# Reordering the first loads, the gate stage and the last sub-blocks of a layer, with two roundings moved to GpSimd

### Which function is being tuned?

```python
def attn(x, wq, bq, wu, bu):                 # 16 heads of 8, keys = values = queries
    q = jnp.einsum('bse,oe->bso', x, wq) + bq
    qh = q.reshape(16, b, s, 8)
    attn = softmax(jnp.einsum('hbqd,hbkd->hbqk', qh, qh) / sqrt(128))
    out = jnp.einsum('hbqk,hbkd->hbqd', attn, qh).reshape(b, s, 128)
    return jnp.einsum('bse,oe->bso', out, wu) + bu

def ffn(x, ...):                             # weights are -1, 0, 1, with a scale per output
    h = silu(tlin(x, w1, s1)) * tlin(x, w2, s2)      # 128 -> 512
    h = gelu(tlin(h, h1, t1)); h = gelu(tlin(h, h2, t2))  # 512 -> 512, exact gelu
    return tlin(h, w3, s3)                           # 512 -> 128

xn = layernorm(x)                            # x: (32, 256, 128) float32
return x + attn(xn, ...) + ffn(xn, ...)
```

### Which lines change?

- Loads: the first 1,024 columns of weights and the first small constants (scales, identity) are issued from ScalarE's queue, weights first, behind its first table load; SyncE waits for the first half of x, then issues the second section of weights ahead of the remaining constants.
- First weights: ScalarE rounds its half ahead of the first tile's high part, GpSimd rounds the other half between the two powers; a gate unit makes its two high products before its two low ones and waits for the low part only there.
- Gated tensor: GpSimd rounds pieces 0 and 1 (piece 1 in the middle of the second section of weights) in place of ScalarE, which rounds 2 and 3 after units 4 and 5.
- Sixth gate: VectorE makes it before the low parts 2 and 3; the q projections and what follows them stand one hidden product later.
- Tail: the last group of weighted values comes directly after the one before it, and the flips and projections of sub-blocks 6 and 7 after both.

```diff
@@ -151,10 +151,9 @@
 
             sp.dma_start(x_nat[:, 0], x[0]).then_inc(sem["x_loaded0"], 16)
             sp.dma_start(x_nat[:, 1], x[1]).then_inc(sem["x_loaded1"], 16)
-            sp.dma_start(mem["small"][:, 0:SMALL_A], io["small"][:, 0:SMALL_A]).then_inc(sem["small_a_loaded"], 16)
-            load_raw(0)
+            sp.wait_ge(sem["x_loaded0"], 16)
+            load_raw(1)
             sp.dma_start(mem["small"][:, SMALL_A:SMALL], io["small"][:, SMALL_A:SMALL]).then_inc(sem["small_b_loaded"], 16)
-            load_raw(1)
             sp.dma_start(y_sum[:], io["xT"]).then_inc(sem["xT_loaded"], 16)
             load_raw(2)
             load_raw(3)
@@ -170,7 +169,8 @@
             pool.memset(mem["minus_half"][:], -0.5).then_inc(sem["const_set"], 1)
             pool.memset(v_aug[:], 1.0).then_inc(sem["ones_set"], 1)
             pool.wait_ge(sem["const_set"], 1)
-            for u in range(TILES):
+
+            def power(u):
                 pool.wait_ge(sem["var_ready"], u + 1)
                 nc.gpsimd.tensor_tensor(mem["rstd"][:, u], mem["var_eps"][:, u], mem["minus_half"][:], ALU.pow).then_inc(sem["rstd_ready"], 1)
 
@@ -184,6 +184,8 @@
                 first, end = SECTIONS[n]
                 pool.wait_ge(sem[f"raw_loaded{n}"], 16)
                 for at in range(first, end, HID):
+                    if n == 1 and at == first + 2 * HID:
+                        gated_high(1)
                     nc.gpsimd.tensor_copy(w_hi[:, at:at + HID], raw[:, at:at + HID]).then_inc(sem["w_rounded"], 1)
 
 
@@ -204,12 +206,19 @@
                 nc.gpsimd.tensor_tensor(parts[:, :, 1], q_full[:, u].rearrange("p s (j d) -> p (s j) d", d=HD), parts[:, :, 0].bitcast(F32),
                                         ALU.subtract).then_inc(sem["q_low_done"], 1)
 
+            def gated_high(k):
+                pool.wait_ge(sem["gated"], k + 1)
+                nc.gpsimd.tensor_copy(up_hi[:, k // KB, k % KB], hf[:, k]).then_inc(sem["gated_high_pool"], 1)
+
             def gated_low(k):
-                pool.wait_ge(sem["gated_high_done"], k + 1)
+                pool.wait_ge(sem["gated_high_pool"], k + 1)
                 high, low = up_hi[:, k // KB, k % KB], up_lo[:, k // KB, k % KB]
                 nc.gpsimd.tensor_tensor(low, hf[:, k], high.bitcast(F32), ALU.subtract).then_inc(sem["gated_low_pool"], 1)
 
+            power(0)
             round_gate_weights()
+            power(1)
+            gated_high(0)
             round_weights(1)
             gated_low(0)
             gated_low(1)
@@ -268,7 +277,7 @@
 
 
             def gated_low(k):
-                dve.wait_ge(sem["gated_high_done"], k + 1)
+                dve.wait_ge(sem["gated_high_done"], k - 1)
                 high, low = up_hi[:, k // KB, k % KB], up_lo[:, k // KB, k % KB]
                 nc.vector.tensor_tensor(low, hf[:, k], high.bitcast(F32), ALU.subtract).then_inc(sem["gated_low_done"], 1)
 
@@ -398,24 +407,23 @@
                 gate(k)
                 if k == 0:
                     xn_low(1)
-                if k == 4:
+                if k == 5:
                     gated_low(2)
-                if k == 5:
                     gated_low(3)
             for k in range(KB, UNITS):
                 gated_low(k)
             for n in range(2 * UNITS):
-                if n == 1:
+                if n == 2:
                     add_bias_q(0)
-                if n == 2:
+                if n == 3:
                     add_bias_q(1)
-                if n == 3:
+                if n == 4:
                     judge_weights(0)
-                if n == 4:
+                if n == 5:
                     turn(0)
-                if n == 5:
+                if n == 6:
                     judge_weights(1)
-                if n == 6:
+                if n == 7:
                     turn(1)
                 if n == 8:
                     judge_weights(3)
@@ -437,14 +445,19 @@
             add_feed_forward(0)
             turn(3)
             add_feed_forward(1)
-            for s in range(SUBS):
+            for s in range(SUBS - 2):
                 turn_outputs(s)
-                if s + 2 < SUBS:
-                    values_out(s + 2)
+                values_out(s + 2)
                 features_out(s)
                 if s + RING < SUBS:
                     turn(s + RING)
                 add_attention(s)
+            turn_outputs(SUBS - 2)
+            turn_outputs(SUBS - 1)
+            features_out(SUBS - 2)
+            features_out(SUBS - 1)
+            add_attention(SUBS - 2)
+            add_attention(SUBS - 1)
             general["vector"](dve)
 
 
@@ -519,13 +532,15 @@
 
             act.wait_ge(sem["ones_ready"], 1)
             load_table(ACT.Silu)
+            act.dma_start(raw[:, W1:H1], io["weights"][:, W1:H1]).then_inc(sem["raw_loaded0"], 16)
+            act.dma_start(mem["small"][:, 0:SMALL_A], io["small"][:, 0:SMALL_A]).then_inc(sem["small_a_loaded"], 16)
+            round_silu_weights()
             xn_high(0)
-            round_silu_weights()
             for k in range(UNITS):
                 silu(k)
                 if k == 0:
                     xn_high(1)
-                if 2 <= k < 2 + KB:
+                if KB <= k < 2 + KB:
                     gated_high(k - 2)
             act.wait_ge(sem["tables_loaded"], 1)
             load_table(ACT.Gelu)
@@ -585,11 +600,12 @@
                     pe.wait_ge(sem["gate_rounded"], 1)
                 if b == 0:
                     pe.wait_ge(sem["xn_hi_done"], u + 1)
-                    pe.wait_ge(sem["xn_lo_done"], u + 1)
                 if k >= UP_SLOTS:
                     pe.wait_ge(sem["gated"], k - UP_SLOTS + 1)
-                for half, at in enumerate((W1, W2)):
-                    for n, a in enumerate((xn_hi, xn_lo)):
+                for n, a in enumerate((xn_hi, xn_lo)):
+                    if b == 0 and n == 1:
+                        pe.wait_ge(sem["xn_lo_done"], u + 1)
+                    for half, at in enumerate((W1, W2)):
                         last = nc.tensor.matmul(up_slot(k)[:, half], w_hi[:, at + b * P:at + (b + 1) * P], a[:, u], start=(n == 0), stop=(n == 1))
                 last.then_inc(sem["up_done"], 1)
 
@@ -756,10 +772,10 @@
                 if h == 1 and 2 <= s < SUBS - 1:
                     project(s - 2)
             weighted_values(GROUPS - 2)
+            weighted_values(GROUPS - 1)
             flip_outputs(SUBS - 2)
+            flip_outputs(SUBS - 1)
             project(SUBS - 2)
-            weighted_values(GROUPS - 1)
-            flip_outputs(SUBS - 1)
             project(SUBS - 1)
             general["tensor"](pe)
 
...
```

More of the change, by code:

```diff
@@ L987 @@
         "q_product q_added q_high_done q_low_done turned moved0 moved1 moved2 moved3 ones_set squared largest_done largest_flipped peak_done peak_spread shift_ready "
-        "weights_judged up_done silu_done gated gated_high_done gated_low_done gated_low_pool hidden_done gelu_done high_done last_high_done low_done down_done ff_added "
+        "weights_judged up_done silu_done gated gated_high_done gated_high_pool gated_low_done gated_low_pool hidden_done gelu_done high_done last_high_done low_done down_done ff_added "
         "v_done v_out scores_done exp_done pv_done o_turned o_inverted o_normed o_flipped o_copied projected attention_added "
```

### Where does the old version spend its time?

One profiled execution on the slowest core, in us unless ns is written; L12 is line 12 of the kernel. 1 busy time (PEld: TensorE's weight loads), 2 busy tenths in 40 slices (PEclk: granted clock), 3 DMA queues, 4 the chain that ended last, 5 costly groups with the idle time before them and its releaser, 6 DMA issues.

```text
span 100.7 us, 1774 instructions; the slowest of 8 cores (98.1 to 100.7 us)
## 1 busy us (share of the span) xinstructions
PE 86.6 (86%) x664; PEld 59.7 (59%) x664; DVE 64.0 (64%) x141; ACT 69.5 (69%) x93; POOL 19.8 (20%) x30
## 2 busy tenths in 40 slices
PE   4959899897999999999999899899999969996310
PEld 3726677585888888787866564465555536643010
DVE  2457597987796996695354971576968752645510
ACT  5004389999869577577355999999999969980000
POOL 4044179940059970000000000000000000000000
PEclk9999999999999999999999999999999999999975
DMA  2899995000000405000000055005052352010010
GB/s 85 140 300 306 293 358 195 0 0 7 0 0 3 184 24 208 0 3 0 7 0 0 0 208 208 0 7 208 0 208 88 126 214 99 7 50 8 26 34 5
DMA packets 3692, 9.09 MB, mean 90 GB/s; under 512 B 352, under 2 KB 1248, under 8 KB 3424
## 3 DMA queue, kind: packets, MB, share of 16 engines
q1 hardware_dynamic: 3680, 8.94, 26.6%
HBM read 4.22 MB, written 0.52 MB: 47 GB/s over the span
## 4 chain that ended last, share of the span: by engine, by line
PE 59%; DVE 12%; DMA 10%; ACT 7%; issue 5%; POOL 2%; SPq 0%; DVEq 0%
PE bank L617 30%; PE bank L696 10%; DMA rows<-in_x 5%; DMA mid_hi<-rows 5%; PE bank L678 5%; PE bank L664 4%; ACT probs L517 3%; PE bank L710 3%; DVE hf L266 3%; ACT probs L481 2%; PE bank L632 2%; PE bank L577 2%; PE bank L703 2%; DVE o_tok L357 1%; ACT L455 1%
## 5 line engine op out<-in xcount | busy, mean ns | idle before, releaser
L517 ACT ACTIVATE probs<-bank,shift 128x1024 f32<-128x1024 f32 x32 | 32.9, 1119 | 1.1 <-PE bank L678 0.8
L696 PE MATMUL bank<-probs,v_aug 128*32 128x256 f32 x256 | 16.9, 384 | 0.4
L499 ACT ACTIVATE bank<-bank,small 128x512 f32<-128x512 f32 x16 | 10.6, 660 | 9.6 <-PE bank L617 9.6
L617 PE MATMUL bank<-up_hi,w_hi 128*128 128x512 f32 x32 | 12.9, 402 | 0.3 <-DVE hf L266 0.3
L617 PE MATMUL bank<-mid_hi,w_hi 128*128 128x512 f32 x32 | 13.0, 406 | 0.0
L617 PE MATMUL bank<-mid_lo,w_hi 128*128 128x512 f32 x32 | 12.6, 395 | 0.0
L617 PE MATMUL bank<-up_lo,w_hi 128*128 128x512 f32 x32 | 12.6, 394 | 0.0
L696 PEld LDWEIGHTS bank<-probs,v_aug 128*32 128x32 f32 x256 | 7.1, 109 | 5.3 <-issue 1.1
L285 DVE TENSOR_TENSOR up_lo<-bank,up_hi 128x512 fp32r<-128x512 f32 x8 | 5.5, 690 | 5.5 <-ACT up_hi L508 5.5
L357 DVE STREAM_TRANSPOSE o_tok<-bank 128x512 f32<-128x512 f32 x8 | 5.7, 710 | 3.8 <-PE bank L696 3.8
L560 PE MATMUL bank<-mid_lo 128*128 128x512 f32 x20 | 6.5, 485 | 1.5 <-DVE mid_lo L227 1.5
(11 more groups left out here) (82 smaller groups left out, 142.3 us busy)
## 6 DMA issues: line engine op xcount, KB each, us to landing
raw<-in_weights SPq DMA_DIRECT2D x2, 1024.0 KB, 11.7
mid_hi<-rows SPq DMA_DIRECT2D x4, 512.0 KB, 3.1
xn_hi<-rows SPq DMA_DIRECT2D x2, 512.0 KB, 2.9
xn_lo<-rows SPq DMA_DIRECT2D x2, 512.0 KB, 2.9
rows<-in_x SPq DMA_DIRECT2D x2, 256.0 KB, 4.2
raw<-in_weights SPq DMA_DIRECT2D x1, 512.0 KB, 5.9
y_sum<-in_xT SPq DMA_DIRECT2D x1, 512.0 KB, 10.8
out_T<-y_sum SPq DMA_DIRECT2D x3, 128.0 KB, 2.8
```

The costliest lines, as they stand in the source:

```text
L499: nc.scalar.activation(hidden_bank(n), hidden_bank(n), ACT.Gelu, scale=scales[:, (2 + layer) * KB + b:(2 + layer) * KB + b + 1]).then_inc( ...
L517: nc.scalar.activation(probs[:, n % E_RING, half].rearrange("p g m -> p (g m)"), score_slot(2 * n + half).rearrange("p g n -> p (g n)"), A ...
L617: last = nc.tensor.matmul(hidden_bank(n), w_hi[:, at + i * HID:at + i * HID + P], h[:, u, i], start=(i == 0 and part == 0), stop=(i == KB ...
L696: last = nc.tensor.matmul(out, v_aug[:, s % 2, h, c, g], probs[:, n % E_RING, g // 2, g % 2, c * POS:(c + 1) * POS], start=(c == 0), stop= ...
```

### How long did it take before?

| | us |
|---|---|
| median of 3 runs (lowest, highest) | 101.76 (101.41, 102.32) |
| the profiled execution | 102.46 |
| its span on the slowest core (all cores 98.1 to 100.7) | 100.7 |
| TensorE busy | 86.6 |
| ScalarE busy | 69.5 |
| VectorE busy | 64.0 |
| GpSimd busy | 19.8 |

### What was expected?

It took first weights' arrival and rounding, ScalarE and VectorE behind TensorE in the gate stage, and an end chain through TensorE and VectorE as bounds: 101.76 - 1.3 (front) - 1.7 (tail) = 98.8 us, range 97.4 to 100.2.

### Faster or slower?

Change in run time: -1.0%.

The changed kernel took 101.38 us (median of 14 runs) against 101.88 us for the kernel before (median of 14) in the same comparison. The ratio, 0.990 with a 95% interval of 0.986 to 0.994, leaves out slow executions (one die at a lower clock, or over 1.5% above the fastest of the same kernel), which are seven of the changed kernel's 14, the profiled one among them; the median of its other seven is 100.86 us. A gain of 1% stands where 3% were forecast. In those seven the median core has a span of 97.55 us, but the slowest of the eight, which sets the time, one of 99.1 us (medians); in seven runs of the kernel before on one chip these were 99.0 and 99.6.

The account below looks back on a forecast made before the run.

Parts of the forecast that it names:

- the tail: End of the kernel: last weighted values, held only by order, run directly behind those before and end 1.7 us earlier.
- the front: First weights to exponentials: 0.7 - 0.4 + 0.7 = 1.0, plus 0.3 for input that lands sooner, 1.3 us gained.
- input that lands sooner: Start of the gate stage: first unit ends about 0.8 us earlier, of which TensorE keeps about 0.3.
- the strongest way to a slower kernel: Small constants behind 512 KB of weights land near 12: front loses 4.3 us, about 103.0 us; slower by over 1%: 0.04.
- 0.7 - 0.4 + 0.7 = 1.0: Sixth gate 0.7 us earlier, less 0.4 for VectorE's two low parts, plus about 0.7 idle before the q projection.
- the casts done before the input was rounded at 9.36: First gate unit: weights cast early, so its high products start at about 9.45, where the first had started at 10.58.
- the rival: Follow-up theory: VectorE's two low parts between sixth and seventh gate cost what the front gained; no chance given.

### Why was the prediction wrong?

The forecast was 98.8 us, made of 1.7 us from the tail and 1.3 us from the front; 101.38 us was measured against 101.88 us before, and the ratio came to 0.990 where 0.971 was forecast (98.8 of 101.76). The step that failed is the sum of the front: it counted 0.3 us for input that lands sooner, and nothing for TensorE's clock. No input landed sooner, the small constants landed later, and behind that wait TensorE's clock was halved on some cores.

The main cause of the missing gain is that TensorE falls to half clock on some of the eight cores at the start, and the slowest core sets the time. The first work of TensorE are the flips, transposes of the normalised input, which need the identity among the small constants; 14 warm-up products, whose results nobody uses, stand ahead of them, and six behind. The change issues the first 512 KB of weights on a second queue, beside x and the small constants; the constants then land at 8.6 to 9.8 us, where the flips had started at 6.7 to 7.7; TensorE, done with its 14 warm-up products, idles 0.8 to 3.0 us, and in the profiled execution three cores dropped to a granted clock of 0.50 (1.2 GHz) behind that wait. Their six products behind the flips took 2.6 to 2.9 instead of 1.6 us, and their first gate product started at 12.0 to 12.8 us instead of 10.5 to 11.4 on the others. With 20 warm-up products in place of 14 and the constants still late (flips at 7.9 to 8.9), no core fell in the profiled execution, the span of the slowest core went from 99.1 to 97.5 us and that of the median core only from 97.55 to 97.05 (medians), and the changed kernel took 99.30 us, 0.979 of the time before (0.971 to 0.986), against 0.990 (0.986 to 0.994) with 14: by the middle values 0.011 of the missing 0.019. The same 20 products in the kernel before, whose constants come in time, made it no faster, 1.005 (1.002 to 1.009). Nor do the somewhat earlier flips explain the gain: with the constants alone put back on SyncE's queue and 14 products, the flips came at 8.05 to 8.88, and three cores fell in an execution of 101.46 us. Only one execution of each kernel was traced; of the others there is the mean clock of each core. In five of the seven executions behind the 0.990, cores with spans of 98.4 to 99.2 us had a mean clock of 0.962 to 0.966, in all four with 20 products no core was below 0.977. That fits, and no more: the mean also holds the half clock after the last work, and a core of the kernel before has 0.966 without a fall at the start.

Point by point:

- The tail was right. The forecast was 1.7 us from running the last weighted values directly behind the others; the tail alone in the kernel before gave 0.982 (0.975 to 0.989), which is 1.8 us of 101.5.
- The late constants were named in the forecast as the strongest way to a slower kernel, at a price of 4.3 us, and given little weight. They happened, at a smaller price: the loads of the change alone in the kernel before cost 1.7% (1.013 to 1.020). Of the two reasons that the forecast gave, that the constants stand behind the weights in one queue and that transfers share the engines, the first was not it: with the constants put back on SyncE's queue, right behind x, and the weights left on ScalarE's, the flips still started at 8.05 to 8.88. With both back on SyncE's queue, constants first, they started at 6.90 to 7.59, and the kernel took 99.01 us, 0.979 (0.977 to 0.981). So the 512 KB issued from ScalarE's queue hold up the constants. Whether the second queue does it or the earlier issue that it allows (at 1.57 us, ahead of the constants, and not at 2.11 behind them) was not separated. The Trainium skill (DMA: Bandwidth & Descriptors, "Issuing engines are not separate DMA queues") states that transfers run on the same 16 DMA engines and interleave, whichever engine starts them. This case agrees: the constants, 73 KB, took 6.6 to 7.8 us from issue to landing beside the 512 KB, and 3.9 to 5.1 us in the kernel before. The weights themselves, issued 0.54 us sooner, landed at 8.0 to 9.4 us, no sooner than before (7.9 to 8.9).
- The forecast read the weight-load row of the flips, which names the constants as what ended its 1.74 us of idle time at 7.68, as a sign that the flips had waited for them before the change already. The matmul row of the same flips names VectorE's normalised rows, and the view of transfers (last number: us from issue to landing) has the constants landed 5.1 us after their issue at 1.65, at about 6.75. There had been 0.9 us of slack on that core, which the new queue used up.

```profile
small<-in_small SPq DMA_DIRECT2D x1, 73.0 KB, 5.1
...
7.71 1.01 PE L566 MATMUL bank<-small,rows 128*128 128x128 f32 x4 [1.33 <-DVE rows L247]
```

- TensorE's clock was missing from the sum altogether. The row that would have shown the danger was there: warm-up products that end between 6.4 and 7.6 us before flips at 6.7 to 7.7. On most cores they bridge the wait for the input with nothing to spare; later input leaves TensorE idle. The Trainium skill describes the two levels (TensorE: Matmul & The Clock Gate, Part 1): the clock follows how busy the engine has lately been. The trace agrees as to the levels, 0.50 on three of the cores that had idled and 1.00 on the others.
- The front fell short even without the clock. With the loads back, all the rest of the front brought the ratio from 0.982 (tail alone) to 0.979, about 0.3 us and within the intervals, not 1.3. Behind the flips the reordering did work: from the first flip to the flip of the largest norm, in the middle of the hidden stage, the five cores at full clock took 33.0 to 33.1 us, against 34.1 to 34.2 with the loads alone, 1.1 us less. But on these cores the flips started 1.2 to 1.9 us later than in the kernel before, so that they reached that point at 41.65 to 42.60 us by the timeline, and at 41.54 to 42.50 before: the loads took back what the order gave. From the first gate product to that point a core took 31.1 us after (10.51 to 41.65) and 31.9 before (9.77 to 41.67): 0.76 us, where 0.7 - 0.4 + 0.7 = 1.0 was forecast. With the loads back the flips are in time, but the first gate product still came no earlier (9.2 to 10.8 us against 9.6 to 10.6 before): the weights landed as late as 9.5 us, and ScalarE, which now rounds them first, began the high part of the input only at 10.04 on that core, where the forecast had the casts done before the input was rounded at 9.36.
- That VectorE's two low parts between the sixth and seventh gate ate the gain was the rival. With 20 warm-up products, moving them back changed 0.979 to 0.981, within both intervals: no.

What stays open: which cores fall to half clock. An idle time of 2.95 us left one core at full clock and one of 1.92 us did not, so its length alone does not decide it. When the warm-up products ended may count too: in the changed kernel, with the constants back and with the low parts in their old places, the six cores that fell at the start had ended them at 6.75 to 7.44 us and idled 1.91 to 2.35, while six others that idled 1.99 to 2.95 had ended them at 6.32 to 6.56. No run tested this. And 20 warm-up products with the loads back were not tried together.

### What carries over to other kernels?

A transfer moved to another engine's queue is not taken off the path: it moves beside those that the first work waits for, so read for each input of that work when it lands and how much slack it has, with the matmul row and not only the weight-load row. Where warm-up products bridge a wait, a later input can cost twice, once by its delay and once by the clock, and with eight cores the worst of them sets the time: look at the granted clock of every core, not only of the page. Try the parts of a bundled change alone; here the tail alone (0.982) did at least as well as the whole (0.990).

### What did the runs show of the hardware that was not expected?

- A late input that left TensorE idle for 1.9 to 2.4 us halved its granted clock on some cores and not on others of the same execution (three of eight in the changed kernel, three of eight with the constants back on SyncE's queue; with the low parts in their old places none of eight at the start, but one later, in the attention), with idle times that overlap.
- In five of the first six kernels profiled one core waited 5.06 to 5.08 us for one move of turned queries between SBUF areas, on the chain of waits, where the median of those moves is 3.1 us before and 3.2 us after the change; in the four profiled later it is on no core's chain. It is in the kernel before (core 2) as well as after (core 0), so it explains no difference between them, but it made these the slowest cores of their pages: from the flip of the largest norm to the last addition they took 53.8 and 51.9 us, the others 52.9 and 51.0 (medians). The line of the changed kernel:

```profile
77.43 5.06 DMA mid_hi<-rows
```
